# Two-layer graph attention: chunk 0's mask conversions on VectorE, unscaled layer-0 weights, an earlier second group, and six last pairs block by block

**Profiler page.** How to read it: one execution, slowest core, us unless ns; L and a number is a source line. 1 busy time by engine, 2 the same in 40 slices (tenths; PEclk the granted TensorE clock), 3 DMA queues, 4 the chain that set the end, 5 groups by cost and what they waited for, 6 DMA issues and landing times.

```text
span 694.5 us, 17569 instructions
## 1 busy us (share of the span) xinstructions
PE 673.1 (97%) x7137; PEld 551.7 (79%) x7137; DVE 634.1 (91%) x1080; ACT 582.2 (84%) x759; POOL 49.3 (7%) x71
## 2 busy tenths in 40 slices
PE   6799999999999999999999999999999999999994
PEld 4488877777777777777777777789888888888884
DVE  4789699899999999999999999997999889899885
ACT  3998888899999989989989989968989769688661
POOL 3441001001001001001001001010000000000000
PEclk8999999999999999999999999999999999999998
DMA  7968567857768668778677677727997886686800
GB/s 234 330 221 273 184 215 241 271 203 256 231 231 266 219 239 277 231 253 255 208 267 245 208 278 208 158 65 139 180 209 167 170 188 155 151 193 137 198 17 17
DMA packets 210739, 142.17 MB, mean 205 GB/s; under 512 B 135392, under 2 KB 177440, under 8 KB 210656
## 3 DMA queue, kind: packets, MB, share of 16 engines
q1 hardware_dynamic: 210096, 139.18, 69.3%
q0 software_dynamic: 560, 1.84, 0.8%
HBM read 71.77 MB, written 35.68 MB: 155 GB/s over the span
## 4 chain that ended last, share of the span: by engine, by line
PE 92%; DVE 5%; issue 1%; DMA 1%; POOL 1%; ACT 0%; SPq 0%; DVEq 0%; POOLq 0%
PE accs L703 12%; PE zp L705 12%; PE zp L553 8%; PE zp L549 8%; PE accs L578 8%; PE zp L550 8%; PE zp L551 8%; PE accs L582 7%; PE accs L584 6%; PE accs L581 6%; PE accs L678 2%; PE zp L692 2%; PE zp L660 2%; PE zp L658 2%; PE accs L602 1%
## 5 line engine op out<-in xcount | busy, mean ns | idle before, releaser
L823 ACT ACTIVATE steep<-zp,shift,scale 128x1024 f32<-128x1024 f32 x128 | 153.7, 1201 | 41.3 <-PE zp L553 41.3
L705 PE MATMUL zp<-tables,split 128*128 128x258 f16 x784 | 173.0, 272 | 0.0
L703 PE MATMUL accs<-tables,mask 128*128 128x258 f16 x784 | 173.0, 273 | 0.0
L910 ACT ACTIVATE steep<-s_b,st 128x512 bf16<-128x512 f32 x256 | 161.1, 710 | 4.6 <-DVE split L1279 4.4
L824 ACT ACTIVATE gentle<-zp,shift,slope 128x1024 f32<-128x1024 f32 x128 | 153.5, 1199 | 0.0
L581 PE MATMUL accs<-hcat,split 128*128 128x129 f16 x784 | 139.5, 219 | 1.4 <-DVE split L1139 1.4
L582 PE MATMUL accs<-hcat,split 128*128 128x128 f16 x784 | 139.7, 222 | 0.0
L584 PE MATMUL accs<-hcat,split 128*128 128x129 f16 x784 | 139.3, 218 | 0.0
L553 PEld LDWEIGHTS zp<-far,mask 128*128 128x128 bf16 x1024 | 79.2, 98 | 61.7 <-issue 2.2
L1128 DVE TENSOR_TENSOR prob<-steep,gentle 128x1024 f32<-128x1024 f32 x98 | 119.7, 1221 | 7.0 <-ACT gentle L824 6.8
L1139 DVE TENSOR_TENSOR split<-prob,split 128x1024 f16<-128x1024 f32 x98 | 119.8, 1222 | 1.9 <-PE accs L578 1.9
(11 more groups left out here) (189 smaller groups left out, 955.9 us busy)
## 6 DMA issues: line engine op xcount, KB each, us to landing
adj_in<-in_adj_dram SPq DMA_DIRECT2D x64, 1024.0 KB, 6.9
mask_kept<-mask SPq DMA_DIRECT2D x64, 512.0 KB, 3.5
xs<-in_x_dram SPq DMA_DIRECT2D x8, 256.0 KB, 7.7
s_b<-st_kept SPq DMA_DIRECT2D x8, 256.0 KB, 3.8
out_dram<-u POOLq DMA_DIRECT2D x7, 256.0 KB, 4.7
adj_in<-mask_kept SPq DMA_TRANSPOSE x32, 6.7
out_dram<-u SPq DMA_DIRECT2D x4, 64.0 KB, 1.9
w0all<-in_L_gnn_W_dram SPq DMA_DIRECT2D x1, 192.0 KB, 5.9
```

Of the source, the lines that this page charges most:

```text
L703: nc.tensor.matmul(U[j][:, 0:HT], over[:, r, blk], tables[:, 0, t, :], start=False, stop=(t == T - 1), skip_group_check=True)
L705: mm = nc.tensor.matmul(V[j][:, 0:HT], under[:, under_slot(c * K + k), blk], tables[:, 1, t, :], start=False, stop=(t == T - 1), skip_grou ...
L823: nc.scalar.activation(steep[:, r, :], zp[r][:, :], ACT.Exp, bias=shift[:, 8:9], scale=scale0[:, 0:1])
L910: ins = nc.scalar.activation(relu[:, n % RELU_RING, i * CW:(i + 1) * CW], s_b[:, c % 2, :], ACT.Relu, bias=st[:, t, 1:2])
```

**Old kernel.**

| what | value |
|---|---|
| time, median of 3 runs (range) | 696.05 us (695.29 to 696.8) |
| the profiled execution's own time, its span | 696.76 us, 694.5 us |
| busy in the span: PE, DVE, ACT, POOL | 97%, 91%, 84%, 7% |
| PE busy of 0:10, 10:20, 20:30, 30:40, 40:60 us | 5.65, 7.09, 7.94, 9.79, 20.00 |
| granted TensorE clock in the same stretches | 1.00, 0.66, 0.83, 1.00, 1.00 |
| DVE busy of 30:40, 40:60, 60:80 us | 8.28, 19.09, 17.00 |
| one conversion of 128x1024: DVE, POOL | 0.68 us, 1.04 us |
| DVE's 128x4 step L1016: usually, and at 44.59 us, while POOL converts | 0.16 us, 1.00 us |
| VectorE's four closings (L1288) start at | 680.97, 683.48, 685.97, 688.46 us |

**Computes.**

```python
h = relu(layernorm(x))
e = einsum('knd,md->knm', h[None] * W0[:, None, :], h) + b0[:, None, None]   # 4 kinds
e = leaky_relu(e, 0.2)
alpha = softmax(where(adj == k + 1, e[k], -9e15), axis=-1)                    # k = 0..3
x = x + alpha @ h
h = relu(layernorm(x))
g = h @ W1
e = leaky_relu((g @ a1)[:, None] + (g @ a2)[None, :], 0.2)
x = x + elu(softmax(where(adj > 0, e, -9e15), axis=1) @ g)
```

**Change tried.**

- All 16 mask conversions of chunk 0 are VectorE's; GpSimd keeps the powers alone.
- Layer 0's first weight row is no longer divided by its largest magnitude: the root and the sign are taken from the raw column, and the exponentials use constant scales. The column and the bias are loaded from ScalarE's queue, each with a semaphore of its own, and the broadcast of all four rows is one later load, used by `prepare_kinds`.
- The second group's high half is kept between the two exponentials of pair 0, and its low half made ahead of the norm of group 2; adjacency loads stand earlier among those of x.
- The last six pairs instead of four go block by block; the flag is read ahead of the last closings; 22 instead of 24 warm-up transposes.

The core of the diff (declarations of the semaphores and of one tile are left out):

```diff
--- before.py
+++ after.py
@@ -44,8 +44,8 @@
 EARLY_SUMS, KEEP_BASE0 = 13, 14
-WARM_UP, KEEP_WARM = 24, 6
-LAST_PAIRS = 4
+WARM_UP, KEEP_WARM = 22, 6
+LAST_PAIRS = 6
 FLIP_G = 12
@@ -296,7 +296,7 @@
             if p < K:
-                return "pool" if p % 2 else "dve"
+                return "dve"
             return "act" if p % 2 == 0 or p % K in ACT_ODD else "dve"
@@ -380,22 +380,18 @@
             load_x(0)
-            sp.dma_start(w0all[:, 0, :], w0[0:1, :].to_broadcast([P, D])).then_inc(w0_landed, 16)
-            sp.dma_start(w0T[:, 0:1], w0[0:1, :].rearrange("k d -> d k"), allow_slow_non_contiguous=True).then_inc(w0_landed, 16)
-            sp.dma_start(bias0[:, :], b0.rearrange("(a k) -> a k", a=1).to_broadcast([P, KINDS])).then_inc(w0_landed, 16)
             load_x(1)
             load_adj(0)
-            load_x(2)
-            load_x(3)
             load_adj(1)
-            for g in range(4, GROUPS):
+            for g in range(2, 6):
                 load_x(g)
-            sp.dma_start(w0all[:, 1:KINDS, :], w0[1:KINDS, :].rearrange("(a k) d -> a k d", a=1).to_broadcast([P, KINDS - 1, D])
-                         ).then_inc(w0_others_landed, 16)
+            load_adj(2)
+            for g in range(6, GROUPS):
+                load_x(g)
+            sp.dma_start(w0all[:, :, :], w0.rearrange("(a k) d -> a k d", a=1).to_broadcast([P, KINDS, D])).then_inc(w0_others_landed, 16)
             sp.dma_start(w0T[:, 1:KINDS], w0[1:KINDS, :].rearrange("k d -> d k"), allow_slow_non_contiguous=True).then_inc(w0_others_landed, 16)
...
             sp.dma_start(a1b[:, :, :], a1.rearrange("(a s e) o -> a s (e o)", a=1, s=2).to_broadcast([P, 2, D])).then_inc(w1_landed, 16)
-            load_adj(2)
             for b in range(BLOCKS):
@@ -415,10 +411,10 @@
                 load_maskT(g)
+            outside = load_flag(sp)
             for j in range(CB):
...
                 sp.dma_start(out[cols((C - 1) * CB + j), :], u[:, j, :]).then_inc(last_stored, 16)
-            outside = load_flag(sp)
             sp.wait_ge(res_stored, 16 * (C - 1))
@@ -472,12 +468,8 @@
-            def convert(p):
-                wait_convertible(pool, p)
-                nc.gpsimd.tensor_scalar(mask_half(p), adj_half(p), -FAR, FAR, ALU.mult, ALU.add).then_inc(converted_pool, 1)
-
             make_rstd(0)
-            pool.wait_ge(w_ready, 2)
+            pool.wait_ge(w_ready, 1)
             nc.gpsimd.tensor_tensor(root[:, :], w0abs[:, :], half[:, :], ALU.pow).then_inc(root_ready, 1)
@@ -491,19 +483,8 @@
                 pool.wait_ge(rest_set, 7 + n)
-            make_rstd(2)
-            convert(1)
-            make_rstd(3)
-            convert(3)
-            for p in range(5, PAIRS, 2):
-                c, k = divmod(p, K)
-                if c == 0 and k in (5, 7, 9, 11):
-                    make_rstd(4 + (k - 5) // 2)
-                if c == 0:
-                    convert(p)
-                if c and k == 11:
-                    make_rstd(GROUPS + c - 1)
-            make_rstd(GROUPS + C - 1)
+            for n in range(2, GROUPS + C):
+                make_rstd(n)
@@ -820,9 +801,10 @@
                 wait(act, maxed, p - 1)
-                nc.scalar.activation(steep[:, r, :], zp[r][:, :], ACT.Exp, bias=shift[:, 8:9], scale=scale0[:, 0:1])
-                nc.scalar.activation(gentle[:, r, :], zp[r][:, :], ACT.Exp, bias=shift[:, 9:10], scale=slope0[:, :]
-                                     ).then_inc(exped, 1)
+                nc.scalar.activation(steep[:, r, :], zp[r][:, :], ACT.Exp, bias=shift[:, 8:9])
+                if p == 0:
+                    keep_turned(1)
+                nc.scalar.activation(gentle[:, r, :], zp[r][:, :], ACT.Exp, bias=shift[:, 9:10], scale=SLOPE).then_inc(exped, 1)
@@ -864,6 +846,8 @@
+            nc.scalar.dma_start(w0T[:, 0:1], w0[0:1, :].rearrange("k d -> d k"), allow_slow_non_contiguous=True).then_inc(w0_landed, 16)
+            nc.scalar.dma_start(bias0[:, :], b0.rearrange("(a k) -> a k", a=1).to_broadcast([P, KINDS])).then_inc(bias0_landed, 16)
             act.wait_ge(consts_set, 6)
@@ -875,7 +859,6 @@
                 if p == 0:
-                    keep_turned(1)
                     make_h(2)
@@ -964,11 +947,11 @@
                         exp_low(c - 1)
+            outside = load_flag(act)
             for j in range(CB):
...
                     exp_low_last(j - 1)
-            outside = load_flag(act)
             exp_low_last(CB - 1)
@@ -1038,37 +1021,32 @@
             def prepare_w0():
-                dve.wait_ge(w0_landed, 48)
-                link(nc.vector.tensor_reduce(scale0[:, 0:1], w0all[:, 0, :], AX.X, ALU.max, apply_absolute_value=True))
-                link(nc.vector.tensor_scalar(scale0[:, 0:1], scale0[:, 0:1], LEAST, None, ALU.max))
-                link(nc.vector.reciprocal(rscale0[:, 0:1], scale0[:, 0:1]))
-                nc.vector.tensor_tensor(w0n[:, 0:1], w0T[:, 0:1], rscale0[:, 0:1], ALU.mult).then_inc(w_ready, 1)
+                dve.wait_ge(w0_landed, 16)
+                link(nc.vector.tensor_reduce(w0abs[:, :], w0T[:, 0:1], AX.X, ALU.max, apply_absolute_value=True))
+                nc.vector.tensor_scalar(w0abs[:, :], w0abs[:, :], LEAST_W0, None, ALU.max).then_inc(w_ready, 1)
+
+            def prepare_flip():
                 dve.wait_ge(w_ready, 1)
-                link(nc.vector.tensor_reduce(w0abs[:, :], w0n[:, 0:1], AX.X, ALU.max, apply_absolute_value=True))
-                nc.vector.tensor_scalar(w0abs[:, :], w0abs[:, :], LEAST_W0, None, ALU.max).then_inc(w_ready, 1)
-
-            def prepare_scales():
-                dve.wait_ge(w_ready, 2)
-                nc.vector.tensor_scalar(slope0[:, :], scale0[:, 0:1], SLOPE, None, ALU.mult)
-                nc.vector.tensor_scalar(shift[:, 0:1], scale0[:, 0:1], GUESS0, None, ALU.mult)
+                link(nc.vector.reciprocal(rw0abs[:, :], w0abs[:, :]))
+                link(nc.vector.tensor_tensor(flip[:, :], w0T[:, 0:1], rw0abs[:, :], ALU.mult))
+
+            def prepare_shift():
+                dve.wait_ge(bias0_landed, 16)
                 nc.vector.tensor_scalar(shift[:, 4:5], bias0[:, 0:1], TOP0, None, ALU.add)
-                nc.vector.tensor_scalar(shift[:, 5:6], bias0[:, 0:1], SLOPE, TOP0, ALU.mult, ALU.add)
-                link(nc.vector.reciprocal(rw0abs[:, :], w0abs[:, :]))
-                link(nc.vector.tensor_tensor(flip[:, :], w0n[:, 0:1], rw0abs[:, :], ALU.mult))
-
-            def prepare_other_w0():
-                others = slice(1, KINDS)
+                link(nc.vector.tensor_scalar(shift[:, 5:6], bias0[:, 0:1], SLOPE, TOP0, ALU.mult, ALU.add))
+
+            def prepare_kinds():
                 dve.wait_ge(w0_others_landed, 32)
-                link(nc.vector.tensor_reduce(scale0[:, others], w0all[:, others, :], AX.X, ALU.max, apply_absolute_value=True))
-                link(nc.vector.tensor_scalar(scale0[:, others], scale0[:, others], LEAST, None, ALU.max))
-                link(nc.vector.reciprocal(rscale0[:, others], scale0[:, others]))
-                link(nc.vector.tensor_tensor(w0n[:, others], w0T[:, others], rscale0[:, others], ALU.mult))
+                link(nc.vector.tensor_reduce(scale0[:, :], w0all[:, :, :], AX.X, ALU.max, apply_absolute_value=True))
+                link(nc.vector.tensor_scalar(scale0[:, :], scale0[:, :], LEAST, None, ALU.max))
+                link(nc.vector.reciprocal(rscale0[:, :], scale0[:, :]))
+                link(nc.vector.tensor_tensor(w0n[:, :], w0T[:, :], rscale0[:, :], ALU.mult))
...
                 dve.wait_ge(rho_max, 1)
-                link(nc.vector.tensor_scalar(shift[:, 1:2], most[:, 0:1], shift[:, 0:1], bias0[:, 0:1], ALU.mult, ALU.add))
+                link(nc.vector.tensor_scalar(shift[:, 1:2], most[:, 0:1], GUESS0, bias0[:, 0:1], ALU.mult, ALU.add))
                 link(nc.vector.scalar_tensor_tensor(shift[:, 6:7], shift[:, 1:2], SLOPE, shift[:, 1:2], ALU.mult, ALU.max))
@@ -1193,18 +1171,19 @@
             norm(0)
-            prepare_scales()
+            prepare_flip()
             norm_stats(1)
...
             convert(0)
+            prepare_shift()
             set_shift()
             norm_stats(2)
+            convert(1)
+            convert(2)
+            low_turned(1)
             norm(2)
-            norm_stats(3)
-            convert(2)
-            norm(3)
             for p in range(PAIRS + 1):
@@ -1214,7 +1193,9 @@
                 if p == 0:
-                    low_turned(1)
+                    convert(3)
+                    norm_stats(3)
+                    norm(3)
                 if p % 2 and p // 2 + 2 < GROUPS:
@@ -1222,16 +1203,15 @@
                         norm(k // 2 + 3)
-                    if k % 2 == 0 and k + 4 < K:
+                    if k + 4 < K:
                         convert(k + 4)
...
                         split_h(k - (K - GROUPS))
-                    if k == 5:
-                        check_lowest()
                     if k == 7:
...
                     if k == 9:
```

(13 more changed lines are left out.)

**Estimate beforehand.** TensorE never waits from about 30 us to the last chunk, so only the first 30 and last 10 us can give: 2.0 + 1.0 + 2.2 + 0.5 = 5.7 us, 696.05 to 690.35; taken as 690.2 us, range 687.4 to 692.8.

**After the run.** New time over old: 0.9962, so close to no change.

The change took 694.51 us (median of 15 runs, 692.19 to 695.2) against 696.8 us before (15 runs). The ratio is 0.9962, 95% interval 0.9954 to 0.9970, so it is faster by 2.3 us. The forecast was 690.2 us with 692.8 us as its upper end.

The account below looks back on a forecast made before the run.

Parts of the forecast that it names:

- end: six pairs, early flags: Last chunk's end: blocks 2.64 us apart, above VectorE's 2.49 us closing, save 2.2 us; reading the flag earlier saves 0.5 us.
- start, to the sixth pair's logits: First 30 us: 2.0 us from an earlier first h plus 1.0 us from ScalarE's wait for the third pair's logits.
- The wait before the last step: At the end, the 0.70 us wait before the last store's input mostly goes as the flag is read earlier: 0.5 us.
- The weight column: Start of the first chunk: column issued first, landing by 6.7 us, so rstd sets the first h, 2.0 us earlier.
- ScalarE's wait of 1.31 us: At 27.92 us, for the third pair's logits: most of it goes as the second group goes ahead, 1.0 us.
- TensorE's clock: Granted at 0.66 between 10 and 20 us, it may stay high as gaps shrink, worth up to 1.5 us.
- The eight conversions: VectorE takes them over at 8 x 0.6 us but loses the stalls beside GpSimd's; counted as nothing.
- The forecast's way to a slower kernel: VectorE falls behind by 4.8 us, weight column lands no earlier, last pairs wait for masks: about 698 us; slower 0.02.

**Why the forecast had the direction right and the size wrong.**

The main cause of the 2.3 us is the end, the six last pairs taken block by block. With the six last pairs and the early flag reads alone, put on the kernel before, the kernel took 694.3 us against 696.85 us, a span 2.5 us shorter. Executions of the change are of two kinds, of which 15 had five with spans of 688.8 to 689.8 us, called quick here, and ten with 690.6 to 691.8 us, the ordinary ones; each kind has a trace. The start wins up to 3.15 us inside the span, but an ordinary execution keeps only 0.9 us of it, as TensorE runs its fifth pair at the lower clock there, and 1.1 us is lost outside the span. 2.5 + 0.9 - 1.1 = 2.3 us.

The forecast summed a change of 5.7 us, and 2.3 us was measured, so 3.4 us are missing. (It also started from 696.05 us, the median of three runs, where 15 runs gave 696.8 us, and took another 0.15 us off for the clock.) By the traces the 3.4 us are:

| term | forecast | measured | short by |
|---|---|---|---|
| end: six pairs, early flags | 2.7 us | 2.5 us (span, end alone) | 0.2 us |
| start, to the sixth pair's logits | 3.0 us | 33.86 - 32.98 = 0.9 us in an ordinary execution, 3.15 us in the quick one | 2.1 us |
| time outside the span | 0 | 3.34 - 2.26 = 1.1 us longer | 1.1 us |

- **The end** (six last pairs so that the blocks finish further apart than VectorE's closing takes, and the flag read early) was right in mechanism and nearly in size. The blocks finish 682.49 - 679.84 = 2.65 us apart and the closing of one takes 2.49 us, so that the last closing starts 0.91 us behind the last scaling instead of 2.82 us; 0.6 us was forecast. The wait before the last step fell from 0.70 us to about 0.1 us, as forecast. The end's worth does not hang on the start: from the sixth pair's first product to the end of the span it is 660.6 us with four last pairs and 657.9 to 658.4 us with six, whatever the start.
- **The weight column** was to bring 2.0 us: landing by 6.7 us, it would let the first h start when the norm's power -1/2, the rstd, was ready, which before the change was at 6.72 us. The column landed in time, as VectorE read it at 5.76 us. (VectorE had six small steps behind the loads before the change, not the five that the forecast speaks of in one place.) But the first h moved only from 8.91 to 7.67 us, 1.24 us. The step that failed is that the rstd stays at 6.72 us: the first x landed at 4.55 us instead of 3.90 us, and the rstd came at 7.38 us. With both small loads back on SyncE's queue behind the first x it landed at 3.97 us, the first h came at 7.09 us, and the kernel took 692.87 us, about 1.5 us less than the whole change. That is more than the 0.4 to 0.6 us of the first h. In that trace the first pair's logits opened 0.62 us earlier than in the ordinary execution (12.13 against 12.75 us) and began at the full clock, so that ScalarE's first exponential started at 14.95 instead of 16.45 us, and the fifth pair opened 1.50 us earlier (26.23 against 27.73 us).
- **ScalarE's wait of 1.31 us** for the third pair's logits was to go, as the second group's low part would no longer be late. It went, but the late low part was not the whole reason. TensorE did wait 1.95 us for the low part, up to 24.55 us, and then it ran the third pair at the lower clock: from its first to its last product it took 27.49 - 24.55 = 2.94 us, against 21.94 - 20.43 = 1.51 us in the quick execution after. These 1.4 us alone are as long as ScalarE's wait, and the fifth pair waited for ScalarE in turn (0.21 us at 30.27 us). So by estimate the slow clock already cost the kernel before up to 1.3 us, in the third pair.
- **TensorE's clock** is the step that failed most. The forecast spoke of it only as a possible gain of 1.5 us, as the gaps shrink, and not as a loss. In an ordinary execution it is a loss: behind a wait of 1.67 us for the exponentials of the third pair TensorE ran most of the fifth pair's logits and the mix at the lower clock, 5.25 us instead of 3.59 us from the fifth pair's first product to the sixth's. Before the change the fifth pair, with which the gapless part begins, ran at the full clock. So the change moved the slow stretch from the third pair to the fifth, and the gain counted for the third pair's wait was lost again there. With 11 dummy transposes in TensorE's two waits the kernel took 693.13 us, against 694.26 us without them on the same chip, and all six spans lay within 0.6 us of each other. The wait does not settle by itself whether the slow stretch comes: of the six traces with the new start and no transposes, all with a wait of 1.67 to 1.85 us there, three have the slow stretch in the fifth pair and three do not. The Trainium skill (TensorE: Matmul & The Clock Gate, "What's actually happening") says that the gate's own timing does not restart with the kernel, so that the point of the switch varies, by about 500 ns either way. Here the first slow stretch of the same kernel ended at 15.0 us in one trace and at 18.3 us in another: it varies, and by more than that figure.
- **Time outside the span** had no place in the forecast, which set a change of the span equal to a change of the time. It went from 2.1 to 2.4 us in 33 executions before to 3.2 to 3.7 us in 22 after. It comes with the start part: 3.2 to 3.7 us with the start alone, 2.2 to 2.3 us with the end alone. Moving the two loads off ScalarE's queue, putting back the scale tiles, and putting back the order of the loads each left it at 3.2 us or more, and moving the eight conversions alone, on the kernel before, left it at 2.3 us or less. What in the rest of the start part (the merged load of the four weight rows, the raw weights' own steps, the second group's place, two fewer warm-up transposes) makes it was not found, and no trace shows what happens there.
- **The eight conversions** that VectorE took over from GpSimd were counted as nothing, and alone they gave 696.31 us against 696.89 us, which the interval does not tell from nothing. The reason given holds in the trace: the first larger-of-two took 2.09 us while GpSimd converted, and 1.23 us without that. The Trainium skill (SBUF — State Buffer, "Who interferes with whom") says that a VectorE instruction with two inputs in SBUF contends with a GpSimd instruction that reads SBUF; the trace agrees with these two numbers. The forecast's way to a slower kernel, VectorE falling behind, did not occur.

One more thing stays open. The start alone, with the old end, had eight quick executions of 11 and took 695.24 us, 1.6 us less than the kernel before. The whole change had seven quick ones of 22, and two of seven on the chip on which the start alone had eight of 11, although the two programs differ only in the last chunk. They ran at different times, and it may be chance; no run tells. With that difference the gains of the two parts, 2.5 and 2.7 us of span, add to more than the 3.4 us between the median spans.

**What to carry to other kernels.**

Where an engine's gapless part begins, look at the waits right in front of it as well as at the work: a slow TensorE stretch costs time where another engine waits for its products (the third pair before, 1.31 us of ScalarE's wait) and in full where TensorE sets the pace (the fifth pair after, 1.66 us). A change of a few us at a kernel's start should be timed over many executions and read from the trace of an ordinary one, as one quick trace showed 5.4 us here where the time moved 2.3 us. Look at what a regrouping of the loads does to the transfer that the start waits for: here the first x came 0.4 to 0.65 us later.

**What the runs showed of the hardware.**

- An exponential of 128x1024 took 1.11 us with a constant scale and 1.20 us with a scale tile, for one more operand read per row. The Trainium skill (ScalarE: Activation LUTs, "What ACT_TABLE_LOAD costs") gives about 93 ns for each pointer operand, which agrees. The whole change took 582.2 - 562.6 = 19.6 us off ScalarE's busy time, and with the scale tiles put back into it that is 582.1 us again. Nothing of it shows in the time, as ScalarE waits for TensorE.
- The granted clock is not to be read alone: in two traces of the change it is given as 1.00 for 10 to 20 us, while products of 512 columns followed one another after 0.43 us from about 13 us on, up to 14.8 us in one and 18.3 us in the other. Their spacing, 0.22 or 0.43 us, tells the level.
- With the two small loads issued from a second queue from 0.80 us on, beside the first x at 0.81 us, and the second x behind it without a pause, the first x landed at 4.36 to 4.55 us in six traces. With the small loads between the two x on one queue it landed at 3.90 to 4.00 us in four. Which of the two moves delays it was not separated.
